# Four weight pieces loaded and cast ahead of the cross-attention context

**Profiler page.** One profiled execution on the slowest core, in us unless ns is written; L12 is line 12 of the kernel. 1 busy time (PEld: TensorE's weight loads), 2 busy tenths in 40 slices (PEclk: granted clock), 3 DMA queues, 4 the chain that ended last, 5 costly groups with the idle time before them and its releaser, 6 DMA issues. The chain is left out here.

```text
span 155.3 us, 2023 instructions; the slowest of 8 cores (154.4 to 155.3 us)
## 1 busy us (share of the span) xinstructions
PE 94.8 (61%) x673; PEld 62.8 (40%) x673; DVE 89.8 (58%) x207; ACT 79.4 (51%) x117; POOL 5.0 (3%) x12
## 2 busy tenths in 40 slices
PE   0000699025999998676466565765565546775774
PEld 0000334024688887454355444643422112232353
DVE  0776898888559985646565365555654312323362
ACT  3078998138028884555554455545535324324452
POOL 2000110000000000000000000000000000030020
PEclk9999999855599999999999999999999999999999
DMA  5999999999999999999999999999999999999982
GB/s 180 223 274 331 330 342 344 340 293 319 348 319 348 331 327 335 342 335 327 342 340 344 319 342 340 338 327 335 335 323 350 338 341 326 329 326 334 325 295 81
DMA packets 8647, 49.38 MB, mean 318 GB/s; under 512 B 961, under 2 KB 1601, under 8 KB 3650
## 3 DMA queue, kind: packets, MB, share of 16 engines
q1 hardware_dynamic: 8642, 49.32, 95.9%
HBM read 48.80 MB, written 0.52 MB: 318 GB/s over the span
## 5 line engine op out<-in xcount | busy, mean ns | idle before, releaser
L299 PE MATMUL ps<-xT,w 128*128 128x256 f16 x448 | 54.3, 281 | 20.5 <-PEq L297 20.5
L346 ACT CAST w<-stage 128x1024 f16<-128x1024 int32 (+5 forms) x52 | 45.5, 879 | 39.4 <-DMA stage<-in_down 21.3
L474 DVE CAST w<-stage 128x1024 f16<-128x1024 int32 (+5 forms) x52 | 31.1, 601 | 49.7 <-DMA stage<-in_down 24.8
L299 PEld LDWEIGHTS ps<-xT,w 128*128 128x128 f16 x448 | 43.9, 100 | 31.0 <-issue 24.8
L321 PE MATMUL ps<-w,hid 128*128 128x512 f16 (+1 forms) x112 | 23.7, 354 | 13.7 <-DVE w L474 12.4
L321 PEld LDWEIGHTS ps<-w,hid 128*128 128x128 f16 x112 | 9.7, 97 | 27.5 <-DVE w L474 18.5
L401 ACT ACTIVATE silu<-gate,gs_eff 128x128 f32<-128x128 f32 x28 | 9.7, 394 | 17.7 <-DVE gate L485 17.7
L329 ACT ACTIVATE stage<-stage,x_row,der 128x1024 f32<-128x1024 f32 x8 | 9.5, 1232 | 4.7 <-DMA stage<-in_ctx 4.7
L485 DVE TENSOR_REDUCE up<-ps 128x256 f32<-128x512 f32 x14 | 9.6, 686 | 3.5 <-PE ps L299 3.1
L255 PE MATMUL ps<-ident,a_q 128*128 128x128 f16 x8 | 1.0, 308 | 15.5 <-ACT a_q L361 15.5
L266 PE MATMUL ps<-w,aT 128*128 128x512 f16 x32 | 9.6, 474 | 1.2 <-ACT aT L366 1.2
(11 more groups left out here) (69 smaller groups left out, 41.7 us busy)
## 6 DMA issues: line engine op xcount, KB each, us to landing
stage<-in_gate_up SPq DMA_DIRECT2D x28, 1024.0 KB, 22.3
stage<-in_down SPq DMA_DIRECT2D x7, 1024.0 KB, 25.4
stage<-in_ctx SPq DMA_DIRECT2D x4, 1024.0 KB, 12.6
stage<-in_down SPq DMA_DIRECT2D x5, 768.0 KB, 23.6
stage<-in_down SPq DMA_DIRECT2D x4, 384.0 KB, 16.9
stage<-in_down SPq DMA_DIRECT2D x5, 256.0 KB, 6.2
x_row<-in_x SPq DMA_DIRECT2D x1, 543.5 KB, 3.8
stage<-in_down SPq DMA_DIRECT2D x2, 192.0 KB, 8.6
```

The costliest lines, as they stand in the source:

```text
L299: mm = pe.matmul(ps[:, 2 * g + a, j * 2 * P:(j + 1) * 2 * P], weights[:, a, k, :], xT[:, k, :, :].rearrange("p m c -> p (m c)"), start=(k ...
L346: nc.scalar.copy(w16[:, ring_slot(p), mine], stage[:, (p + CTX_SLOTS) % STAGE, mine]).then_inc(act_cast, 1)
L474: V.tensor_copy(w16[:, ring_slot(p), mine], stage[:, (p + CTX_SLOTS) % STAGE, mine]).then_inc(dve_cast, 1)
```

**Old kernel.**

| | before |
|---|---|
| time, median of 3 runs | 156.46 us (156.45 to 156.94) |
| profiled execution: its own time / span of the slowest core | 156.66 us / 155.3 us |
| busy: PE, VectorE, ScalarE | 94.8, 89.8, 79.4 us |
| moved by DMA | 49.38 MB, mean 318 GB/s |
| chain that ended last | DMA of the down pieces 34% of the span, PE 5%, VectorE 1% |
| SyncE's load issue waited on gate/up matmuls | 76.0 us in 28 waits |

**Computes.**

```python
def fake_quant(x, scale, zp):                       # 0..255
    return (jnp.clip(jnp.round(x / s + z), 0, 255) - z) * s
q = lambda a, b: fake_quant(a, x1_scale, x1_zp) @ fake_quant(b, x2_scale, x2_zp)

x = x + tanh(g_xattn) * q(layernorm(x), ctx)        # x (2, 512, 1024), ctx (2, 1024, 1024)
h = layernorm(x)                                    # FF = 3584, weights are -1, 0, 1 as int32
gate_out = h @ (gate_t * gate_s[:, None]).T
up_out = h @ (up_t * up_s[:, None]).T
x = x + tanh(g_ffn) * ((silu(gate_out) * up_out) @ (down_t * down_s[:, None]).T)
```

**Patch.** ctx is issued behind gate/up pieces 0 to 3 instead of ahead of all pieces; the slots of each stay what they were. Both engines cast pieces 0 to 3 ahead of the ctx tiles, in the part of their programs where x is quantised; all ctx tiles then come behind the transposed x on ScalarE and behind its low part on VectorE.

```diff
             sp.dma_start(x_row[:, :], x).then_inc(x_in, 16)
+            for p in range(LEADING):                       # LEADING = 4
+                sp.dma_start(stage[:, p + CTX_SLOTS, 0:piece_words(p)], piece_source(p)).then_inc(piece_in[p], 16)
             for s in range(CTX_SLOTS):
                 sp.dma_start(stage[:, s, :].bitcast(F32), ctx_in[:, s, :]).then_inc(ctx_arrived[s], 16)
...
-            for p in range(PIECES):
+            for p in range(LEADING, PIECES):
                 slot, before = (p + CTX_SLOTS) % STAGE, p - STAGE
# ScalarE
             act.wait_ge(recip_ready, 1)
-            ctx_affine_tile(0)
-            ctx_affine_tile(1)
             act.wait_ge(xq_normed, 1)
             nc.scalar.activation(xq[:, :], xq[:, :], ACT.Relu, scale=R1, bias=Z1).then_inc(xq_affine, 1)
-            ctx_affine_tile(2)
...
             nc.scalar.activation(a_q[:, :], xq[:, :], ACT.Identity, bias=unmagic[:, :],
                                  accum_out=rows[:, 0:1]).then_inc(a_ready, 1)
-            ctx_affine_tile(3)
+            for p in range(LEADING):
+                cast(p)
             act.wait_ge(a_turned, 1)
             nc.scalar.activation(aT[:, 0, :, :], turned_a, ACT.Identity, bias=C1).then_inc(aT_hi, 1)
-            for k in range(4, KT):
+            for k in range(KT):
                 ctx_affine_tile(k)
...
-            cast(0)
-            cast(1)
...
             for p in range(2, PIECES):
-                cast(p)
+                if p >= LEADING:
+                    cast(p)
# VectorE
+            cast(0)
+            dve.wait_ge(xq_affine, 1)
+            V.tensor_scalar(xq[:, :], xq[:, :], QMAX, MAGIC, ALU.min, ALU.add).then_inc(xq_rounded, 1)
+            for p in range(1, LEADING):
+                cast(p)
+            dve.wait_ge(aT_hi, 1)
+            V.scalar_tensor_tensor(aT[:, 1, :, :], ...).then_inc(aT_lo, 1)
             clipped = clip_ctx(0)
             ctx_to_integers(0, clipped)
-            dve.wait_ge(xq_affine, 1)
-            V.tensor_scalar(xq[:, :], xq[:, :], QMAX, MAGIC, ALU.min, ALU.add).then_inc(xq_rounded, 1)
...
-            dve.wait_ge(aT_hi, 1)
-            V.scalar_tensor_tensor(aT[:, 1, :, :], ...).then_inc(aT_lo, 1)
             for k in range(4, KT):
                 after = clip_ctx(k)
                 ctx_to_integers(k - 1, clipped)
                 clipped = after
             ctx_to_integers(KT - 1, clipped)
-            cast(0)
...
-            cast(1)
...
             for p in range(2, PIECES):
-                cast(p)
+                if p >= LEADING:
+                    cast(p)
```

More of the change, by code:

```diff
@@ L35 @@
 LAG = 2
+LEADING = 4
 DOWN_BLOCKS = ((0, 512, 4), (512, 384, 4), (896, 128, 14))
@@ L534, in vector_program @@
             V.tensor_scalar(xq[:, :], x1[:, :], meanvar[:, 0:1], rstd, ALU.subtract, ALU.mult).then_inc(xq_normed, 1)
+            cast(0)
[4 more added lines that the diff above has]
+            dve.wait_ge(aT_hi, 1)
+            V.scalar_tensor_tensor(aT[:, 1, :, :], turned_a, C1, aT[:, 0, :, :], ALU.add,
+                                   ALU.subtract).then_inc(aT_lo, 1)
             clipped = clip_ctx(0)
             ctx_to_integers(0, clipped)
-            dve.wait_ge(xq_affine, 1)
-            V.tensor_scalar(xq[:, :], xq[:, :], QMAX, MAGIC, ALU.min, ALU.add).then_inc(xq_rounded, 1)
             clipped = clip_ctx(1)
@@ L551, in vector_program @@
             V.tensor_scalar(CCK, KC, CC, None, ALU.mult).then_inc(row_consts_ready, 1)
-            dve.wait_ge(aT_hi, 1)
-            V.scalar_tensor_tensor(aT[:, 1, :, :], turned_a, C1, aT[:, 0, :, :], ALU.add,
-                                   ALU.subtract).then_inc(aT_lo, 1)
             for k in range(4, KT):
```

**Forecast.** The prediction took transfers to bound the kernel. Piece 9 flowing from 51.9 us, against a queue dry at about 46.7, left a 5.2 us gap paid once in an otherwise full stream: 161.5 us, 80% range 159.0 to 163.4.

**After the run.** Slower: a run takes 5.3% more time than it did.

The changed kernel takes 164.63 us (median of 4 runs, 164.40 to 164.86) against 156.45 us: a ratio of 1.0527, 95% interval 1.0505 to 1.0548, or 8.2 us. The direction was forecast; 164.63 lies above the range. The profiled execution took 164.55 us, its slowest core spans 163.2 us.

The account below looks back on a forecast made before the run.

Parts of the forecast that it names:

- the gap, set at 5.2 us: Load stream between the queue running dry at about 46.7 us and piece 9 flowing from 51.9 us: empty for 5.2 us.
- the gap is paid once: Stream behind the gap: the lead is rebuilt, as a piece takes 1.75 us of matmuls and 3.1 us of transfer.
- The transfers bound the kernel: Whole load stream, about 330 GB/s per slice past the first 12 us: only a gap or rate change moves the end.
- The queue runs dry near 46.7 us: Load queue: 14.2 MB need no gate/up matmul, so it is dry at about 46.7 us unless piece 0 is used.
- The first gate/up matmul at 47.3 us: Start of gate/up: last ctx block at 31.4 us, product ended at 36.9, then 10.4 us of chain give 47.3.
- The total of 36.9: End of the product, 27.4 us before: last ctx block at 31.4, then scalings, clip and round steps and matmuls.
- The chain from the read of the product to the first gate/up matmul, 10.4 us: Work between the product and the first gate/up matmul: unchanged by the edit at 10.4 us.
- Piece 9 flows 4.6 us after that matmul: Restart of loading: piece 0 free at 50.5 us, about 1.4 us for issue and first data, flowing from 51.9.
- The way out that the prediction named: No loss: weights ahead of ctx arrive up to 3.9 us earlier, first pieces at full clock, 156.4 us; within 0.3%: 0.04.

**Why the prediction was right in kind and too small.**

The main cause of the 8.2 us is the empty load queue between 46 and 54 us. Loads that need no gate/up matmul amount to x, ctx and nine pieces, 14.2 MB, in either order; with ctx 4 MB later the first gate/up matmul moves from 38.0 to 48.5 us (mean of the cores), so the first slot that only a matmul can free comes free after the queue has run dry. With twelve slots instead of nine and the rest of the change kept, the kernel took 156.6 us, the same as before (ratio 0.9996, 0.9970 to 1.0022), with the first gate/up matmul just as late. With the slots of the four early pieces freed by their casts instead of their matmuls it took 159.5 us, and the hole moved to the next such wait.

So the mechanism was right and two terms of the sum were too small: the gap, set at 5.2 us, measured 6.7, and the time behind it, set at nothing ("the gap is paid once"), measured 1.4. Step by step:

- The transfers bound the kernel, and only a gap or a change of rate in the stream moves the end: right. With twelve slots the slowest core moved 315 GB/s through the whole stretch of the hole and 337 and 343 behind it, and lost nothing that shows to lateness.
- The queue runs dry near 46.7 us: from 46 us on, until its restart, no core moved more than 120 GB/s. That is a little early, but at 45 us the stream of a core was also 0.2 MB, or 0.7 us, ahead of the kernel before, so it cost nothing. Right.
- The first gate/up matmul at 47.3 us: this step was 1.2 us too early (47.6 to 49.7 us, mean 48.5). The last ctx block landed nearly as estimated (31.4 us; mean 31.6). The last rounded tile came 5.0 us after it, and from there to the read of the product it took 1.6 us, where 1.0 had been counted; the read came at 38.1 us in the mean, against 36.9. (The total of 36.9 leaves 4.5 us for the way to the last rounded tile, but the steps as the prediction lists them add up to 36.0 only; that slip brought the figure nearer to the truth, which is luck.) The VectorE step that GpSimd's broadcast held up (1.80 instead of 0.69 us on core 5) is about 0.6 us of this: with the scale row loaded right behind x, so that the broadcast ran elsewhere, the way took 4.4 us. As ctx landed 0.3 us later in that run, the first gate/up matmul came only 0.4 us earlier, and the kernel took 164.4 us.
- The chain from the read of the product to the first gate/up matmul, 10.4 us: 10.4 in the mean. Right.
- Piece 9 flows 4.6 us after that matmul (3.2 of matmuls, 1.4 of issue and first bytes): 4.9 in the mean, 4.2 to 5.7, of which 3.6 until piece 0 was used. Nearly right, 0.3 us too little.
- "The gap is paid once": this step failed. The stream did not come back at its full rate. Summed over the 8 cores by single microseconds, it moved 0.3 TB/s in the mean from 46 to 54 us, some 2.4 TB/s from 54 to 68 us, and 2.6 to 2.7 TB/s in the rest. The prediction had set 1.75 us of matmuls against 3.1 us of transfer for a piece. That the queue fills again came true: by 60 us every core had three or four loads under way. That the stream is then back at its full rate did not follow from it.

Counted in bytes, the stream of a core (mean of the eight) was 2.24 MB behind the kernel before at 54 us, which is 6.7 us of transfer at 335 GB/s: the predicted 5.2, 1.2 for the first gate/up matmul and 0.3 for the restart. At 68 us it was 2.72 MB behind, or 8.1 us: the thin part adds 1.4. Some 0.6 us had come back by 150 us, and the cores' spans are 7.5 us longer in the mean, the slowest one's 7.9, against 8.2 in the medians of the times. (An execution of the kernel before with twelve slots, which has no hole either, was 0.2 to 0.3 MB further at both times, so these sizes hold to within about 1 us.) Each of the two errors alone would have left the time within the range; it took both to pass 163.4 us.

The thin part is not a peculiarity of one execution: with two pieces ahead instead of four, where the loss was 2.4 us, and with the four slots freed by their casts, the 11 to 13 us behind the hole ran at 2.4 TB/s in the mean too; with twelve slots, without a hole, they ran at 2.7. Its second half is not for want of loads: from 60 to 68 us the transfer engines of core 1 were busy 0.99 of the time and moved 308 GB/s, where 1.00 moved 345 on core 2 before. Ahead of 58 us some cores did run short once more (core 0 moved 57 GB/s from 56 to 57 us). Why the busy engines moved less was not separated; eight cores that start again together is a candidate that no run tests.

The way out that the prediction named did not happen. Weights arrived no faster than ctx at the start: in the first 12 us a core moved 230 GB/s in the mean, against 226 before. And the first gate/up matmuls ran at half clock as before (granted 0.50 from 48 to 52 us on core 5).

**What to carry to other kernels.**

In this kernel, which its transfers bound, a reordering of the loads cost nothing as long as the queue never ran dry. To tell ahead whether one will, count the bytes that can be issued without waiting for the late consumer, find when the stream has carried them, and compare this with the moment at which that consumer frees its first slot. The loss began only past that crossing (none at 0 pieces ahead, 2.4 us at two, 8.2 us at four), and the reduced rate behind the hole cost 1.4 us more, which a count of bytes does not give. A staging slot should be freed by what last reads it (here the cast, for piece 0 some 38 us before its matmuls were done), not by a later step that happens to be counted: that alone took the kernel from 164.6 to 159.5 us.

**What the runs showed of the hardware.**

While some cores had hardly begun to load again, others loaded faster than in the full stream: from 54 to 55 us of the changed kernel cores 0, 2 and 4 moved 418, 410 and 418 GB/s and cores 1, 3 and 5 moved 131, 131 and 98; with all cores loading a core has about 335 in the mean. The Trainium skill, HBM Reference, "Specifications (TRN2)", says that two cores share a memory domain, with about 425 GB/s for a core alone and 358 for each of two; the trace agrees nearly with the first (418) and stays a little under the second (335). It does not show which cores share.

A VectorE rounding step took 1.80 us instead of 0.69 while GpSimd's broadcast of 1.56 us ran. On all eight cores of the changed kernel one clip or rounding step was held in this way (1.3 to 1.8 us), and it ended about 0.55 us behind the end of the broadcast; with the broadcast at 14 us none took longer than 0.70. The Trainium skill, SBUF — State Buffer, "SBUF: two separate sides", says that GpSimd and VectorE, the latter in some of its instructions, share a pair of ports, which one instruction holds to its end while the other waits; the trace agrees with that. In the kernel's time the stall did not show (164.40 us without it, 164.63 with it).

From the issue of piece 9 into an idle queue to the first bytes it took about 1 us on cores 0, 2, 4 and 7, 1.3 and 1.4 us on cores 6 and 5, and about 2 us on cores 1 and 3.
